# Dispatching rows to experts: a slot table made on TensorE, gathers and scatters inside the expert loop, linear loads behind it

**Profiler page.** One profiled execution on the slowest core, in us unless ns is written; L12 is line 12 of the kernel. 1 busy time (PEld: TensorE's weight loads), 2 busy tenths in 40 slices (PEclk: granted clock), 3 DMA queues, 4 the chain that ended last, 5 costly groups with the idle time before them and its releaser, 6 DMA issues.

```text
span 3060.2 us, 35365 instructions
## 1 busy us (share of the span) xinstructions
PE 2037.9 (67%) x10329; PEld 1594.6 (52%) x10329; DVE 1629.2 (53%) x5072; ACT 937.1 (31%) x2022; POOL 1542.8 (50%) x1544
## 2 busy tenths in 40 slices
PE   6599877777665199994445655655445655655699
PEld 4488644444444199994334444444334444444577
DVE  4100133333336155555467787777567777777554
ACT  4234300000001044442434443442534443442132
POOL 1100177777771500004577777772577777772243
PEclk9799966666665599997767878778777787787599
DMA  5244444444332599994444444441344444441000
GB/s 181 109 183 193 172 121 121 130 122 127 116 104 50 184 339 341 349 345 152 130 131 137 129 137 137 128 138 33 103 131 138 128 138 138 129 138 31 1 14 29
DMA packets 210380, 432.64 MB, mean 141 GB/s; under 512 B 34916, under 2 KB 117389, under 8 KB 203725
## 3 DMA queue, kind: packets, MB, share of 16 engines
q0 software_dynamic: 69280, 195.96, 23.1%
q1 hardware_dynamic: 131548, 225.86, 21.1%
q10 hardware_dynamic: 9360, 8.52, 0.8%
HBM read 343.69 MB, written 87.33 MB: 141 GB/s over the span
## 4 chain that ended last, share of the span: by engine, by line
POOL 32%; PE 28%; DVE 17%; issue 15%; ACT 3%; DMA 3%; DVEq 1%; ACTq 0%; SPq 0%; POOLq 0%
POOL arena L1230 16%; POOL arena L675 14%; PE banks L398 9%; PE banks L1334 3%; PE banks L1020 3%; PE banks L1335 3%; DVE arena L1511 2%; DVE arena L1420 2%; POOL xg L930 2%; ACT parts L1058 1%; PE banks L1032 1%; PE banks L1718 1%; PE banks L1802 1%; DVE arena L1476 1%; DVE arena L1088 1%
## 5 line engine op out<-in xcount | busy, mean ns | idle before, releaser
L1230 POOL DMA_INDIRECT arena<-ht,srcT x884 | 894.6, 1012 | 311.8 <-issue 265.8
L675 POOL DMA_INDIRECT arena<-tr,idx1T x442 | 423.7, 959 | 358.9 <-DMA tr<-arena 224.6
L1334 PE MATMUL banks<-arena,XT 128*128 128x264 f32 x884 | 374.0, 514 | 93.0 <-DVE arena L1511 58.8
L686 PE MATMUL banks<-arena 128*128 128x256 f32 x442 | 236.9, 634 | 175.1 <-DMA arena<-tr,idx1T 174.6
L1335 PE MATMUL banks<-arena,XT 128*128 128x264 f32 x884 | 344.2, 479 | 0.0
L1511 DVE TENSOR_TENSOR arena<-arena,nrmT 128x528 f32<-128x528 f32 x448 | 311.5, 699 | 21.0 <-ACT nrmT L1283 21.0
L398 PE MATMUL banks<-parts 128*128 128x512 f32 x1200 | 279.9, 396 | 49.8 <-DVE parts L426 49.8
L1334 PEld LDWEIGHTS banks<-arena,XT 128*128 128x128 f32 x884 | 215.3, 257 | 156.2 <-DVE arena L1511 64.5
L711 DVE TENSOR_TENSOR X<-X,banks 128x256 f32 x221 | 91.5, 414 | 371.6 <-PE banks L687 370.9
L398 PEld LDWEIGHTS banks<-parts 128*128 128x128 f32 x1200 | 229.2, 191 | 99.6 <-DVE parts L426 51.5
L1261 ACT ACTIVATE arena<-iorow,dlT 128x128 bf16<-128x128 f32 x896 | 267.1, 386 | 0.3
(11 more groups left out here) (305 smaller groups left out, 3327.7 us busy)
## 6 DMA issues: line engine op xcount, KB each, us to landing
arena<-in_L_ffn_w_dram SPq DMA_DIRECT2D x195, 512.0 KB, 6.2
tr<-arena SPq DMA_DIRECT2D x50, 1024.0 KB, 3.9
XT<-dld SPq DMA_DIRECT2D x56, 512.0 KB, 4.3
arena<-ht,srcT POOLq DMA_INDIRECT x884
xg<-arena SPq DMA_DIRECT2D x13, 640.0 KB, 3.6
arena<-xg SPq DMA_DIRECT2D x65, 128.0 KB, 6.6
yg<-arena ACTq DMA_DIRECT2D x65, 128.0 KB, 6.0
arena<-tr,idx1T POOLq DMA_INDIRECT x442, 2.8
```

The source lines that it names most:

```text
L675: pool.indirect_dma_start(Gr[:, n, h, :], None, TR, bass.IndirectOffsetOnAxis(ap=idx1T[:, q:q + 1], axis=0)).then_inc(d_g[n], 16)
L686: ten.matmul(B[n][:, 0:D], OHr[:, n, 0, :], Gr[:, n, 0, :], start=True, stop=False)
L1230: pool.indirect_dma_start(G[c % NG4][:, j, :], None, HT[L], bass.IndirectOffsetOnAxis(ap=srcT[:, q:q + 1], axis=0)).then_inc(d_gat[c % NG4 ...
L1334: ten.matmul(B[n][:, 0:MSG], OH[b][:, 2 * j, :], G[c % NG4][:, 2 * j, 0:MSG], start=True, stop=False)
```

**Old kernel.**

| | before |
|---|---|
| time, median of 3 runs | 3058.79 us (3057.81 to 3060.6) |
| time of the profiled execution | 3061.98 us, span 3060.2 us |
| busy: PE (matmuls) | 2037.9 us, 67% |
| busy: PEld (weight loads of PE) | 1594.6 us, 52% |
| busy: DVE | 1629.2 us, 53% |
| busy: Pool | 1542.8 us, 50% |
| busy: ScalarE (ACT) | 937.1 us, 31% |

**Reference program.**

```python
x = x + relational_graph_layer(layernorm(x))
x = x + _L0_ffn_ref(layernorm(x))            # the block that the diff touches
x = x + two_graph_attention_layers(layernorm(x))
x = x + small_experts(layernorm(x))

def _L0_ffn_ref(x, gate_w, gate_b, w1, w2, w3):          # 16 experts, hidden 512
    probs = softmax(x @ gate_w + gate_b)
    top_probs, top_idx = top_k(probs, 2)
    top_probs = top_probs / sum(top_probs)
    dispatch = sum(one_hot(top_idx, 16) * top_probs[..., None], axis=-2)
    hidden = silu(x @ w1[e]) * (x @ w2[e])               # for each expert e
    return sum_e (hidden @ w3[e]) * dispatch[e]
```

**Modification.**

- Buffers: XS holds the normalised rows in the tokens' own order (row 0 is zeros) and YS the results, ordered by choice and token; XG, YG and the zero-filling of XG are gone.
- A table of slots: for each pair, DVE writes its slot as a row and a tile number, makes two one-hot matrices from them, and TensorE multiplies these (50 matmuls of 130 columns), which gives for every slot the token that sits there. Two small tables follow from it: which row of XS a slot reads (fri) and which row of YS it writes (toi).
- Pool then works inside the expert loop: per tile one indirect gather from XS (three tiles ahead) and one indirect scatter to YS, of the results of two tiles back. ScalarE's stores of results and SyncE's plain loads of rows are gone.
- The running sums over tiles, 25 dependent additions, become two scans. The exponentials of the first 15 tiles are placed between ScalarE's copies of turned tiles, after tile 16.
- Combining reads YS with linear loads, two of 640 KB for each group of five tiles.
- The list of the tiles' experts is made by a compare, a reduction and a small matmul across partitions.

```diff
-        XG = dram("xg", [MT * P, D])
-        YG = dram("yg", [MT * P, D])
+        XS = dram("xs", [1 + NP, D])
+        YS = dram("ys", [2 * KTH + MT * P, D])
...
-            for k in range(MT // 5):
-                sync.wait_ge(gm_ok, (13 * k + 12) // GS + 1)
-                sync.dma_start(XG[k * 5 * P:(k * 5 + 5) * P, :].rearrange("(t p) d -> p t d", p=P),
-                               zer.rearrange("p (o d) -> p o d", o=1).to_broadcast([P, 5, D])).then_inc(d_zg, 16)
+            sync.dma_start(XS[0:1, :], zer[0:1, :]).then_inc(d_zg, 16)
...
-            vec.tensor_tensor(both[:, t0:t1, :], oh2[0][:, t0:t1, :], oh2[1][:, t0:t1, :], ALU.add).then_inc(both_ok, 1)
+            vec.tensor_tensor(both[b].rearrange("p (r t) -> p t r", t=n), oh2[0][:, t0:t1, :], oh2[1][:, t0:t1, :],
+                              ALU.add).then_inc(both_ok, 1)
             vec.wait_ge(both_ok, b + 1)
-            for i in range(t0, t1):
-                vec.wait_ge(seen_ok, i + 1)
-                vec.tensor_tensor(seen[:, i + 1, :], seen[:, i, :], both[:, i, :], ALU.add).then_inc(seen_ok, 1)
+            vec.tensor_tensor_scan(sums[b], first[b], both[b], 0.0, ALU.mult, ALU.add).then_inc(seen_ok, 1)
             vec.wait_ge(rk_ok, b + 1)
-            step(vec.tensor_copy(place[:, t0:t1, :], B[2 + b][:, 0:n * R].rearrange("p (t r) -> p t r", t=n)))
+            step(vec.tensor_copy(place[:, t0:t1, :], B[2 + b][:, 0:n * R].rearrange("p (r t) -> p t r", t=n)))
...
+            step(vec.tensor_scalar(le_, ts_, iocol[:, 0:1], None, ALU.is_le))
+            vec.tensor_reduce(ejc, le_, AX, ALU.add).then_inc(ec_ok, 1)
             step(vec.scalar_tensor_tensor(place, rows_of(ts_, NT), float(P), place, ALU.mult, ALU.add))
             for k in range(2):
                 step(vec.tensor_tensor(oh2[k], oh2[k], place, ALU.mult))
                 step(vec.tensor_reduce(posf[:, k, :], oh2[k], AX, ALU.add))
-            vec.tensor_copy(posi, posf).then_inc(ej_ok, 1)
-            cj = cmp_.rearrange("p (j r) -> p j r", r=R)
-            step(vec.tensor_tensor(cj[0:1], ts_[0:1].rearrange("p (o r) -> p o r", o=1).to_broadcast([1, MT, R]),
-                                   iorow[0:1, 0:MT].rearrange("p (j o) -> p j o", o=1).to_broadcast([1, MT, R]), ALU.is_le))
-            step(vec.tensor_reduce(ej[0:1, 0:MT], cj[0:1], AX, ALU.add))
-            n = dv.put(vec.tensor_scalar(ej[0:1, 0:MT], ej[0:1, 0:MT], -1.0, None, ALU.add))
-            vec.memset(eji[0:1, MT:], 0).then_inc(ej_ok, 1)
-            vec.wait_ge(dv.sem, n)
-            vec.tensor_copy(eji[0:1, 0:MT], ej[0:1, 0:MT]).then_inc(ej_ok, 1)
+            step(vec.tensor_scalar(til_, posf, 1.0 / P, 0.5 / P - 0.5, ALU.mult, ALU.add))
+            step(vec.tensor_scalar(til_, til_, WHOLE, None, ALU.add))
+            step(vec.tensor_scalar(til_, til_, -WHOLE, None, ALU.add))
+            step(vec.scalar_tensor_tensor(row_, til_, -float(P), posf, ALU.mult, ALU.add))
+            for k in range(2):
+                vec.tensor_tensor(ohp[:, k], iorow.rearrange("p (o c) -> p o c", o=1).to_broadcast([P, NT, P]),
+                                  row_[:, k, :].rearrange("p (t o) -> p t o", o=1).to_broadcast([P, NT, P]),
+                                  ALU.is_equal).then_inc(ix_ok, 1)
+                if k == 0:
+                    vec.wait_ge(er_ok, 1)
+                    vec.tensor_scalar(eji[0:1, 0:MT], B[5][0:1, 0:MT], -1.0, None, ALU.add).then_inc(ej_ok, 1)
+                hi, lo = ohj[:, k, :, 0:MT], ohj[:, k, :, MT:2 * MT]
+                step(vec.tensor_tensor(hi, iorow[:, 0:MT].rearrange("p (o c) -> p o c", o=1).to_broadcast([P, NT, MT]),
+                                       til_[:, k, :].rearrange("p (t o) -> p t o", o=1).to_broadcast([P, NT, MT]), ALU.is_equal))
+                n = dv.put(vec.tensor_scalar(lo, hi, lo1[:, 0:1], None, ALU.mult))
+                vec.wait_ge(dv.sem, n)
+                t0 = k * KTH // P
+                vec.tensor_tensor(hi, hi, iorow[:, t0:t0 + NT].rearrange("p (t o) -> p t o", o=1).to_broadcast([P, NT, MT]),
+                                  ALU.mult).then_inc(ix_ok, 1)
+            vec.wait_ge(id_ok, 1)
+            step(vec.tensor_copy(half2, B[0][:, MT:2 * MT]))
+            step(vec.scalar_tensor_tensor(slot, B[0][:, 0:MT], float(P), half2, ALU.mult, ALU.add))
+            step(vec.scalar_tensor_tensor(spare, slot, 0.0, spare, ALU.is_equal, ALU.mult))
+            dv.put(vec.tensor_tensor(toi, slot, spare, ALU.add))
+            step(vec.tensor_scalar(half2, slot, float(KTH), -float(KTH), ALU.is_ge, ALU.mult))
+            vec.tensor_tensor(fri, slot, half2, ALU.add).then_inc(fr_ok, 1)
...
-            act_norm(LN1)
-            act_exp(lg[:, 0:HALF, :], 1)
+            act_norm(LN1, then=lambda i: act_exp(lg[:, 0:HALF, :], 1) if i == HALF + 1 else None)
...
+            ten.wait_ge(ec_ok, 1)
+            ten.matmul(B[5][0:1, 0:P], ejc, ident[:, :], start=True, stop=True).then_inc(er_ok, 1)
+            for k in range(2):
+                ten.wait_ge(ix_ok, 2 * k + 2)
+                for i in range(NT):
+                    mm = ten.matmul(B[0][:, 0:2 * MT], ohp[:, k, i, :], ohj[:, k, i, :], start=(k == 0 and i == 0),
+                                    stop=(k == 1 and i == NT - 1))
+            mm.then_inc(id_ok, 1)
...
-            pool.wait_ge(ej_ok, 1)
-            pool.wait_ge(d_zg, 16 * (MT // 5))
-            for i in range(NT):
-                for k in range(2):
-                    pool.indirect_dma_start(XG, bass.IndirectOffsetOnAxis(ap=posi[:, k, i:i + 1], axis=0), XN[:, i, :],
-                                            None).then_inc(d_sc, 16)
+
+
+        def pool_moe():
+            def rows_of_tile(j):
+                pool.indirect_dma_start(XGt[j % NW], None, XS,
+                                        bass.IndirectOffsetOnAxis(ap=fri[:, j:j + 1], axis=0)).then_inc(d_xg[j % NW], 16)
+
+            def results(j):
+                pool.wait_ge(yo_ok, j + 1)
+                pool.indirect_dma_start(YS, bass.IndirectOffsetOnAxis(ap=toi[:, j:j + 1], axis=0), yst[j % 2],
+                                        None).then_inc(d_yg[j % 2], 16)
+
+            pool.wait_ge(fr_ok, 1)
+            pool.wait_ge(d_xs, 16 * NGR)
+            pool.wait_ge(d_zg, 16)
+            for j in range(NW):
+                rows_of_tile(j)
+            for j in range(MT):
+                if j + NW < MT:
+                    pool.wait_ge(tn_ok, j + 1)
+                    rows_of_tile(j + NW)
+                if j > 1:
+                    results(j - 2)
+            results(MT - 2)
+            results(MT - 1)
...
+            for g in range(NGR):
+                sync.wait_ge(xn_ok, LN1 + (g + 1) * GT)
+                sync.dma_start(XS[1 + g * GT * P:1 + (g + 1) * GT * P, :].rearrange("(t p) d -> p t d", p=P),
+                               XN[:, g * GT:(g + 1) * GT, :]).then_inc(d_xs, 16)
...
         def sp_moe():
-            sync.wait_ge(ej_ok, 3)
+            sync.wait_ge(ej_ok, 2)
             for j in range(NW):
+                if j == NW - 1:
+                    sync.wait_ge(fr_ok, 1)
                 sp_tile(j)
-            sync.wait_ge(d_sc, 32 * NT)
-            for j in range(NW):
-                sp_grouped(j)
-            for j in range(MT):
-                if j + NW < MT:
-                    sp_grouped(j + NW)
-                    sp_tile(j + NW)
+            for j in range(NW, MT):
+                sp_tile(j)
             sp_last_rows()
+
+        def sp_combine():
+            sync.wait_ge(d_yg[0], 16 * 33)
+            sync.wait_ge(d_yg[1], 16 * 32)
+            for g in range(NGR):
+                if g > 1:
+                    sync.wait_ge(cb_ok, (g - 1) * GT)
+                for k in range(2):
+                    t0 = 1 + k * KTH + g * GT * P
+                    sync.dma_start(YB[g % 2][:, k], YS[t0:t0 + GT * P, :].rearrange("(t p) d -> p t d", p=P)).then_inc(d_cb[g % 2], 16)
...
-        def act_out(j):
-            c = j % 2
-            act.wait_ge(yo_ok, j + 1)
-            act.dma_start(YG[j * P:(j + 1) * P, :], yst[c]).then_inc(d_yg[c], 16)
-
         def act_moe():
-            act.wait_ge(d_sc, 32 * NT)
+            act.wait_ge(d_xs, 16 * NGR)
             act_turned_rows(0)
             for j in range(MT):
                 if j + 1 < MT:
                     act_turned_rows(j + 1)
                 act_up(j)
-                if j:
-                    act_out(j - 1)
-            act_out(MT - 1)
...
-        def pool_combine():
-            pool.wait_ge(d_yg[0], 16 * 33)
-            pool.wait_ge(d_yg[1], 16 * 32)
-            for i in range(NT):
-                if i > 3:
-                    pool.wait_ge(cb_ok, i - 3)
-                for k in range(2):
-                    pool.indirect_dma_start(YB[i % 4][:, k, :], None, YG,
-                                            bass.IndirectOffsetOnAxis(ap=posi[:, k, i:i + 1], axis=0)).then_inc(d_g[i % 4], 16)
-
         def dve_combine(g):
```

(90 more changed lines are left out.)

**Effect.** Faster: a run takes 2.7% less time than it did.

The kernel after the change takes 2980.07 us (median of 8 runs, 2976.61 to 2982.26), against 3061.73 us for the kernel before in the same series: a ratio of 0.9733, 95% interval 0.9722 to 0.9743, or 82 us less. The profiled execution took 2982.63 us, its span is 2980.9 us.

The account below looks back on a forecast made before the run. The prediction took the expert loop as bound by TensorE, about 350 us for 65 tiles, and the change as acting on three joints around it; 41 + 9 + 15 + 3 = 68 us saved gave 2990 us, with 8 chances in 10 between 2970 and 3008.

Parts of the forecast that it names:

- Front, 41 us forecast: Ahead of the expert loop: a table plus first gather, 29 us, replaces 70 us from first scatter to first expert matmul.
- Scans and early exponentials, 9 us forecast: Before the scatters: 25 running sums (4.3 us) become two scans, most of DVE's 9.5 us wait for ScalarE goes; 9 us together.
- Behind the loop, 15 us forecast: In the combining: DVE's 24.2 us wait for gathered rows goes, linear loads need one longer start; 15 us saved.
- the term of about 9 us: Behind the loop: linear loads need one longer start, scatter then load, about 9 us, before DVE's own work sets the pace.
- Loop, 3 us forecast: In the expert loop, taken as bound by TensorE: ScalarE loses its store, counted as 3 us saved.
- The way to a slower kernel: Expert loop: Pool's transfers compete with weight loads, feeding it late; 1.3 us more per tile, 85 us back, 3075 us.

**Why the prediction was right, and where its sizes were off.**

The kernel became 82 us faster (0.9733, 0.9722 to 0.9743); 2990 us was forecast, 2980.07 us measured.

The main cause is the front: 50 scatters of Pool in series, 65.0 us long, stood between the routing and the first expert matmul, and a table made by DVE and TensorE with one gather per tile took their place. The first expert matmul came 80.3 us behind the first statistics of the routing in place of 129.8. With the scatters, the zero-filling and the plain row loads put back into the changed kernel, all else left, it took 3028.8 us, 51 us more, and the first expert matmul came after 128.9 us. In that kernel the scatters took 72.3 us in place of 65.0, so some 7 of the 51 us are not what the change saved.

- **Front, 41 us forecast:** from the first scatter to the first expert matmul it took 69.9 us before, and from the slots to the first expert matmul 29.2 after, 40.7 less. That the sum came out so close is in part luck, since errors of its terms cancel: the comparisons and passes that make the one-hot matrices took 15.7 us for 17 (3,200 elements 3.49 us for the 3.8 derived from a row of 1040 elements, 1,625 elements 0.67 or 1.85), matmuls and small steps 5.4 for 5 (1.0 ahead of the comparisons, 4.4 behind them), first gather and turning 8.1 for the 7 that were set down without a row.
- **Scans and early exponentials, 9 us forecast:** the slots stood 51.2 us behind the first statistics, where the first scatter had started after 59.9, 8.7 earlier. These two parts alone, in the kernel before, brought the first expert matmul 8.8 us closer to the first statistics and gave 7.0 us of time (0.9976, 0.9967 to 0.9985).
- **Behind the loop, 15 us forecast, 21.1 measured:** the mechanism was right: DVE's wait of 24.2 us for gathered rows went. With Pool's gathers put back in the combining, 24 us came back, and a wait of 23.6 us with them. Mis-sized was the term of about 9 us that was taken off for one longer start of the linear loads. DVE had started to combine 7.1 us behind the last matmul before too, and did so after 11.8 now, so only 4.7 us were added. Nor did the loads set this start, since they had landed 2.3 us before the first sum: DVE waited 4.0 us at the barrier for Pool in place of 0.9 for ScalarE, and then cleared a buffer for 5.3 us in place of 3.9. From the first sum to the last statistics it took 36.8 us in place of 62.6.
- **Loop, 3 us forecast, 8.2 measured:** the forecast took the loop as bound by TensorE from end to end and gave 3 us for ScalarE's store without working them out. TensorE's own step held up to the 24th tile (5.24 us before, 5.23 after). Behind it the store's cost was its wait in ScalarE's order: the copy behind it waited for the previous tile's result, 29.0 us in 24 tiles. The 30 steps of 5.31 to 5.38 us cost 3.4 us more than 5.23 would, three longer ones 2.1, and the end of the loop behind the last tile's start was 2.0 us longer. With the store moved to Pool alone, in the kernel before, the loop fell from 350.1 to 344.8 us; the kernel's time hardly moved (0.9992, 0.9983 to 1.0001), since Pool held the barrier behind the loop for 6.5 us.
- **The way to a slower kernel**, Pool's transfers feeding the loop late at 1.3 us a tile: it did not come. Pool's gather and scatter took 2.1 us of a step of 5.23 us, the gathers were issued three tiles ahead, and PE shows no wait for rows in the loop.

The terms forecast sum to 68 us, those measured to 78.7 (49.4 + 8.2 + 21.1); the start of the routing was 3.6 us later and the rest of the kernel 4.1 us shorter. Of the 3.6 us, 1.7 are DVE's new constants ahead of the first statistics, which the prediction did not count. Of the 4.1 us, 1.4 lie in the projection behind the combining, where the granted clock was 1.00 in place of 0.91; the others were not traced to a cause.

**What to carry to other kernels.**

A series of indirect transfers between two stages costs its issue pace times its count, here 50 times 1.3 us: inverting the index so that each tile of the next stage fetches its own rows puts the same transfers inside that stage, where Pool is idle. Price an issue that stands in an engine's order by the wait ahead of it, not by its own length, and look at who has to finish before the next barrier when it is moved to another queue. Where a wait for data is replaced by a later start, take off only what the new start adds to the old one, and look at what else the engine has to do before it.

**What the runs showed of the hardware that was not expected.**

With the scatters put back into the changed kernel, Pool's indirect transfers stretched from 0.97 us to between 1.46 and 3.57 us while DVE ran long operations with two inputs in SBUF beside them (3,200 and 1,625 elements, written in bfloat16), and six of them ended 0.84 to 0.86 us behind the end of such an operation; with only short DVE operations beside them (0.42 us) they took 0.96 to 1.16 us. In the kernel before with the scans and early exponentials alone, the scatters start as early (980.89 for 981.41) but the table's operations are not there, and all 50 take 64.8 us (to 1045.68) in place of 72.3. The changed kernel shows the same thing in its expert loop: 60 of Pool's transfers began while DVE's subtraction of 1,024 elements (1.23 us, two inputs in SBUF) was running, and 59 of them ended 0.85 or 0.86 us behind its end, among them the longest transfer of the loop, 1.96 us from 1348.96. That Pool waits for DVE's operation, and not for something else that ends with it, is an inference from these ends. The Trainium skill, "SBUF — State Buffer", section "Who interferes with whom", says that a DVE instruction with two SBUF inputs contends with a GpSimd instruction that reads SBUF, and calls the shared port pair an exclusive lock. The traces agree with it in these ends; the first scatter with the scatters put back, which was issued 0.54 us ahead of the first comparison, took 1.02 us.
